# Ternary feed-forward weights made inside the up projections, the second norm kept in SBUF, barriers around the feed-forward stages removed, and w2 read in 1 MB groups

## The edit

Stage 2 no longer makes ternary weights. The host hands w1 and w3 over in 43 contiguous chunks of 128 hidden columns (padded with zeros), and each chunk is loaded in f32 and made ternary in SBUF by the same two VectorE instructions one chunk ahead of the up projections that use it; the first one is made at the head of stage 3. w2 is made ternary during the first 29 chunks of stage 4 and stored. The transposed second norm is copied from PSUM straight into the tile that stage 4 reads. The barriers between stages 3 and 4 and between 4 and 5 are gone, with single waits in their place. Stage 5 reads w2 in groups of four hidden chunks (1 MB), three groups ahead, and takes a group's products token tile by token tile; y is stored by ScalarE's queue.

```diff
 # stage 2, behind each of the 64 passes
-        emit_quant(3)
     prev_tail[0]()
-    emit_quant(len(q_tiles))
...
 # stages 3 and 4: made in SBUF
+    def p4_loads(hc):
+        ring = hc % 2
+        b.w("sync", "dve", wq_done.get((1, hc - 2), 0))
+        wq_ld[(1, hc)] = b.dma("sync", f"d{4 + ring}", w1f[ring][:], t["w1c"][hc])
...
+    def quantize(dst, src, thb):
+        i = b.V.tensor_scalar(gts[:], src, stats[:, thb:thb + 1], None, ALU.is_gt)
...
+        i = b.V.scalar_tensor_tensor(dst, src, stats[:, thb + 1:thb + 2],
+                                     gts[:], ALU.is_lt, ALU.subtract)
...
+    p4_loads(0)
     p3_loads(0)
+    p4_quant(0)
     for q in range(16):
...
-            i = b.V.tensor_copy(x2stg[par][:, g * 1024:(g + 1) * 1024],
-                                PT3[g][:])
+            i = b.V.tensor_copy(x2T3[:, g * 8:(g + 1) * 8, q * 128:(q + 1) * 128],
+                                _r(PT3[g], "p (ec d) -> p ec d", ec=8))
...
-        x2stg_free[par] = dma3(
-            b, "scalar", f"s{2 + par}",
-            _r(t["x2sp"], "(ec p) T -> p ec T", p=128)[:, :, q * 128:(q + 1) * 128],
-            _r(x2stg[par][:], "p (ec d) -> p ec d", ec=16), 4)
-
-    b.barrier(bst)
...
 # stage 4, for each chunk hc, behind its matmuls
+        if hc + 1 < NHC:
+            p4_quant(hc + 1)
+        if hc + 2 < NHC:
+            p4_loads(hc + 2)
+        for k in range(hc * NHC // W2_DONE_AT, min(NHC, (hc + 1) * NHC // W2_DONE_AT)):
+            w2_quant(k)
+            if k + 2 < NHC:
+                w2_load(k + 2)
...
-    b.barrier(bst)
...
 # stage 5
+    HGS = [(h, min(4, NHC - h)) for h in range(0, NHC, 4)]
+    steps = [(tg, fh, g) for tg in range(4) for fh in range(2) for g in range(len(HGS))]
...
-                if hc + 1 < NHC:
-                    p5_w2load(tg, fh, hc + 1)
...
+        if k + 3 < len(steps):
+            p5_w2load(k + 3)
+        if fh == 0 and g == 1 and tg + 1 < 4:
             p5_gload(tg + 1)
...
+        for tb in range(4):
+            if g == 0:
+                b.w("tensor", "dve", ps_free.get(tb, 0))
+            for hc in range(h0, h0 + n):
+                for f2 in range(2):
+                    i = b.T.matmul(PS[tb][:, f2 * 512:(f2 + 1) * 512],
+                                   gwin3[gr][:, hc, tb * 128:(tb + 1) * 128],
...
-            y_store[(tg, tb)] = b.dma("sync", f"s{par}", t["y"][q0:q0 + 128, :],
-                                      xrel[par][:])
...
+            xrel_lastuse[tb] = b.dma("scalar", f"s{tb}", t["y"][q0:q0 + 128, :],
+                                     xrel[tb][:])
```

More of the change, by code:

```diff
@@ L35 @@
 NHC = 43
-HC_LAST = HID - 42 * 128
+HIDP = NHC * 128
 ENGS = ("sync", "gpsimd", "vector", "scalar", "tensor")
@@ L81, with __init__, bf @@
 class Carve:
-    def __init__(self, tensor, total):
+    def __init__(self, tensor, kb0, kb1):
         self.t = tensor
[L84 to L88, removed]
+        self.off = kb0 * 512
+        self.end = kb1 * 512
+    def bf(self, cols):
+        assert self.off + cols <= self.end, (self.off, cols, self.end)
         ap = self.t[:, self.off:self.off + cols]
@@ L91, in take, with f32 @@
         return ap
+    def f32(self, cols):
+        return self.bf(2 * cols).bitcast(F32)
 class Bld:
@@ L157, in emit_program @@
     pa, pb = t["pa"], t["pb"]
-    BFA, FAA = t["BFA"], t["FAA"]
+    SB = t["SB"]
     bst = {}
@@ L171, in emit_program @@
         return
[L173 to L188, removed]
+    ar = Carve(SB, 0, 204)
+    wsb = ar.bf(16 * 2048)
+    xnb = [ar.bf(2048), ar.bf(2048)]
+    xhT = [ar.bf(2048), ar.bf(2048)]
+    sqscr = ar.bf(2048)
+    qks = [ar.bf(1024), ar.bf(1024)]
+    fmstg = [ar.bf(2048), ar.bf(2048)]
+    vstg = [ar.bf(2048), ar.bf(2048)]
+    xin = [ar.f32(2048), ar.f32(2048)]
+    ctile = [ar.f32(128), ar.f32(128)]
+    stile = [ar.f32(128), ar.f32(128)]
+    t1f = [ar.f32(1024), ar.f32(1024)]
+    t2f = [ar.f32(1024), ar.f32(1024)]
+    wtl = [ar.f32(2048), ar.f32(2048)]
+    spscr = ar.bf(2048)
     wsb3 = _r(wsb, "p (ec d) -> p ec d", ec=16)
     sp_tiles = []
[L193 to L199, removed]
+    for mat, acc in (("w1c", 25), ("w3c", 26), ("w2c", 27)):
+        for pc in range(NHC):
+            sp_tiles.append((mat, pc, acc))
     sp_idx = [0]
@@ L209, in emit_spass_tiles @@
             k = sp_idx[0]
-            mat, r0, f0, fw, acc = sp_tiles[k]
-            rows = 128 if mat != "w2T" else min(128, HID - r0)
+            mat, pc, acc = sp_tiles[k]
+            rows, fw = 128, 2048
             slot = k % 2
             b.w("sync", "act", sp_done.get(k - 2, 0))
-            c_ld = b.dma("sync", f"d{4 + slot}", wtl[slot][0:rows, 0:fw],
-                         t[mat][r0:r0 + rows, f0:f0 + fw])
+            c_ld = b.dma("sync", f"d{4 + slot}", wtl[slot][:], t[mat][pc])
             b.w("scalar", f"d{4 + slot}", c_ld)
@@ L480, in emit_program @@
         return
[L482 to L492, removed]
@@ L493, in emit_program @@
-    recro = [fa.take(512), fa.take(512)]
-    mld = b.dma("sync", "d6", masksb[:], t["masks"])
[L497 to L539, removed]
@@ L541, in emit_program @@
-    sqscr2 = [fa.take(2048), fa.take(2048)]
+    ar = Carve(SB, 0, 204)
+    masksb = ar.bf(NSLOT * 8 * 512)
+    kwin = [ar.bf(4096), ar.bf(4096), ar.bf(4096)]
+    vwin = [ar.bf(4096), ar.bf(4096), ar.bf(4096)]
+    qwin = [ar.bf(512), ar.bf(512), ar.bf(512)]
+    PTr = [ar.bf(512) for _ in range(4)]
+    attstg = [ar.bf(512), ar.bf(512)]
+    rb_sb = [ar.f32(512), ar.f32(512)]
+    recro = [ar.f32(512), ar.f32(512)]
+    mld = b.dma("sync", "d6", masksb[:], t["masks"])
     win_free = {}
@@ L690, in emit_program @@
         return
[L692 to L701, removed]
+    x2T = Carve(SB, 0, 64).bf(16 * 2048)
+    ar = Carve(SB, 64, 176)
+    wosb = ar.bf(16 * 2048)
+    attT = [ar.bf(2048), ar.bf(2048)]
+    sqscr = ar.bf(2048)
+    x2tok = ar.bf(2048)
+    xown = [ar.f32(2048), ar.f32(2048)]
+    xpstg = [ar.f32(2048), ar.f32(2048)]
+    a0 = Carve(SB, 176, 204)
+    w1f0, w3f0 = a0.f32(2048), a0.f32(2048)
+    gts = a0.bf(2048)
+    r10, r30 = a0.bf(2048), a0.bf(2048)
+    a1 = Carve(SB, 64, 176)
+    w1f = [w1f0, a1.f32(2048)]
+    w3f = [w3f0, a1.f32(2048)]
+    r1s = [r10, a1.bf(2048)]
+    r3s = [r30, a1.bf(2048)]
+    astg = [a1.bf(2048), a1.bf(2048)]
+    gstg = [a1.bf(2048), a1.bf(2048)]
+    w2f = [a1.f32(2048), a1.f32(2048)]
+    w2rs = [a1.bf(2048), a1.bf(2048)]
+    gwin0 = a1.bf(NHC * 512)
+    x2T3 = _r(x2T, "p (ec T) -> p ec T", ec=16)
     wosb3 = _r(wosb, "p (ec f) -> p ec f", ec=16)
@@ L719, in emit_program @@
     x2tp_done = {}
-    up_freeA = {}
+    x2_tok_done = {}
     def p3_loads(q):
@@ L731, in p3_loads, with p4_quant @@
                            t["x_own"][q * 128:(q + 1) * 128, :])
+    wq_ld = {}
+    wq_done = {}
+    def p4_loads(hc):
+        ring = hc % 2
+        b.w("sync", "dve", wq_done.get((1, hc - 2), 0))
+        wq_ld[(1, hc)] = b.dma("sync", f"d{4 + ring}", w1f[ring][:], t["w1c"][hc])
+        b.w("sync", "dve", wq_done.get((3, hc - 2), 0))
+        wq_ld[(3, hc)] = b.dma("sync", f"d{6 + ring}", w3f[ring][:], t["w3c"][hc])
+    gts_free = [0]
+    def quantize(dst, src, thb):
+        i = b.V.tensor_scalar(gts[:], src, stats[:, thb:thb + 1], None, ALU.is_gt)
+        c = b.sig(i, "dve")
+        b.w("vector", "dve", c)
+        i = b.V.scalar_tensor_tensor(dst, src, stats[:, thb + 1:thb + 2],
+                                     gts[:], ALU.is_lt, ALU.subtract)
+        c = b.sig(i, "dve")
+        b.w("vector", "dve", c)
+        return c
+    r_mm_done = {}
+    def p4_quant(hc):
+        ring = hc % 2
+        b.w("vector", f"d{4 + ring}", wq_ld[(1, hc)])
+        b.w("vector", "pe", r_mm_done.get((1, hc - 2), 0))
+        wq_done[(1, hc)] = quantize(r1s[ring][:], w1f[ring][:], 16)
+        b.w("vector", f"d{6 + ring}", wq_ld[(3, hc)])
+        b.w("vector", "pe", r_mm_done.get((3, hc - 2), 0))
+        wq_done[(3, hc)] = quantize(r3s[ring][:], w3f[ring][:], 19)
+    p4_loads(0)
     p3_loads(0)
+    p4_quant(0)
     for q in range(16):
@@ L756, in emit_program @@
         attT_free[q] = c_mm
-        if P3SUB < 2:
-            continue
         b.w("scalar", "pe", c_mm)
         b.w("vector", "pe", c_mm)
[L761 to L771, removed]
-        ln_stats_psum(b, t, X, sqscr, 0)
[L773 to L778, removed]
+        ln_stats_psum(b, t, X, sqscr, 0)
+        b.w("vector", f"s{par}", xp_free.get(par, 0))
+        i = b.V.tensor_scalar(xpstg[par][:], X[:, 0:2048], stats[:, 2:3],
                               stats[:, 6:7], ALU.subtract, ALU.mult)
@@ L782, in emit_program @@
         b.w("vector", "dve", c)
-        b.w("vector", f"s{par}", xp_free.get(par, 0))
-        i = b.V.tensor_add(xpstg[par][:], tmpf[:], xown[par][:])
+        b.w("vector", f"d{2 + par}", xown_ld[q])
+        i = b.V.tensor_add(xpstg[par][:], xpstg[par][:], xown[par][:])
         cxp = b.sig(i, "dve")
@@ L836, in emit_program @@
[L836 to L841, removed]
```

(239 more changed lines are left out.)

98 lines of the change are left out of this document (14 added, 84 removed).

## The program it belongs to

```python
x = x + layernorm(attn(layernorm(x), Wqkv, Wout))     # x: (4, 4096, 2048) f32, 16 heads of 128, causal, rope
x = x + layernorm(ffn(layernorm(x), w1, w3, w2))

def ternary_quant(w):
    s = mean(abs(w))
    return clip(round(w / s), -1, 1) * s              # forward value

def ffn(x, w1, w3, w2):                               # HIDDEN = 5461
    h1 = einsum('bsd,hd->bsh', x, ternary_quant(w1))
    h3 = einsum('bsd,hd->bsh', x, ternary_quant(w3))
    return einsum('bsh,dh->bsd', silu(h1) * h3, ternary_quant(w2))
```

## Where the time went without the edit

| | |
|---|---|
| median of 3 runs | 6899.23 us (6884.95 to 7127.08) |
| span of the profiled execution, slowest core | 6884.1 us (cores 6859.1 to 6884.1 us); time of that execution: the run of 6884.95 us lies beside it |
| TensorE matmul busy | 4857.2 us, 71% of the span |
| VectorE busy | 2250.7 us, 33% |
| ScalarE busy | 1417.3 us, 21% |
| mean granted TensorE clock of the cores | 0.833 to 0.838 |
| HBM read, written | 729.18 MB, 181.75 MB |

### One profiled run, no edit

How to read it: one execution, slowest core, us unless ns; L and a number is a source line. 1 busy time by engine, 2 the same in 40 slices (tenths; PEclk the granted TensorE clock), 3 DMA queues, 4 the chain that set the end, 5 groups by cost and what they waited for, 6 DMA issues and landing times.

```text
span 6884.1 us, 58985 instructions; the slowest of 8 cores (6859.1 to 6884.1 us)
## 1 busy us (share of the span) xinstructions
PE 4857.2 (71%) x20684; PEld 1972.0 (29%) x20684; DVE 2250.7 (33%) x2417; ACT 1417.3 (21%) x1543; POOL 56.5 (1%) x175
## 2 busy tenths in 40 slices
PE   4765777759954455566579983554999999786566
PEld 2332333324420011111112221222444444333233
DVE  3544555523336655544432222332000000010122
ACT  1221222235311122233345540111000000000000
POOL 0000000000000000000000000000000000000000
PEclk9877888879976677777789996777999999898788
DMA  6455444466445545544433215333222222345544
GB/s 144 134 148 122 145 133 137 144 177 235 154 144 184 188 161 172 183 154 154 170 121 80 72 34 120 92 92 107 56 56 64 56 55 55 110 135 168 170 149 147
DMA packets 763499, 881.28 MB, mean 128 GB/s; under 512 B 538368, under 2 KB 629972, under 8 KB 715302
## 3 DMA queue, kind: packets, MB, share of 16 engines
q1 hardware_dynamic: 552540, 678.95, 31.7%
q10 hardware_dynamic: 177396, 165.01, 7.1%
...
HBM read 729.18 MB, written 181.75 MB: 132 GB/s over the span
## 4 chain that ended last, share of the span: by engine, by line
PE 61%; DVE 17%; DMA 7%; issue 7%; ACT 5%; another core or an unknown queue 2%; SPq 1%; ACTq 1%; DVEq 0%; POOL 0%; POOLq 0%
PE pa L882 9%; PE pb L899 9%; PE pa L372 7%; PE pa L376 6%; PE pb L631 5%; PE pb L627 5%; PE pa L589 4%; PE pa L985 4%; PE pb L985 4%; ACT BFA L601 3%; DVE BFA L528 3%; PE pb L749 2%; PE pa L749 2%; PE pb L660 2%; DVE FAA L390 2%
## 5 line engine op out<-in xcount | busy, mean ns | idle before, releaser
L372 PE MATMUL pa<-BFA 128*128 128x512 bf16 x2560 | 1018.2, 398 | 251.6 <-DMA BFA<-wqkvT 173.5
L627 PE MATMUL pb<-BFA 128*128 128x512 bf16 x1280 | 551.0, 430 | 705.6 <-ACT BFA L601 454.6
L376 PE MATMUL pa<-BFA 128*128 128x512 bf16 x2560 | 1014.5, 396 | 0.0
L601 ACT ACTIVATE BFA<-pa,biascsb 128x1024 bf16<-128x1024 f32 x640 | 705.1, 1112 | 1442.6 <-DVE BFA L528 683.5
L882 PE MATMUL pa<-BFA 128*128 128x512 bf16 (+1 forms) x2752 | 603.0, 380 | 36.7 <-DMA BFA<-r3sp 36.7
L899 PE MATMUL pb<-BFA 128*128 128x512 bf16 (+1 forms) x2752 | 601.0, 379 | 0.0
L985 PE MATMUL pa<-BFA 128*128 128x512 bf16 (+1 forms) x1376 | 365.2, 389 | 259.8 <-DMA BFA<-w2rsp 239.2
L631 PE MATMUL pb<-BFA,ones_b 128*1 128x512 bf16 x1280 | 533.7, 417 | 0.0
L909 DVE SCALAR_TENSOR_TENSOR BFA<-pb,stats,BFA 128x2048 bf16<-128x2048 f32 (+1 forms) x43 | 101.1, 2351 | 1127.9 <-PE pb L899 1127.9
L611 DVE TENSOR_TENSOR BFA<-BFA 128x512 bf16<-128x512 bf16 x512 | 195.2, 422 | 837.1 <-ACT BFA L601 837.0
L589 PE MATMUL pa<-BFA 128*128 128x512 bf16 x1280 | 424.1, 425 | 20.3 <-DMA BFA<-vsp 20.3
...
## 6 DMA issues: line engine op xcount, KB each, us to landing
...
```

The costliest lines, as they stand in the source:

```text
L372: i = b.T.matmul(pa[:, dh * 1024: dh * 1024 + 512], xhT[par][:, ec * 128:(ec + 1) * 128], wsb3[:, ec, dh * 1024: dh * 1024 + 512], start=( ...
L376: i2 = b.T.matmul(pa[:, dh * 1024 + 512: dh * 1024 + 1024], xhT[par][:, ec * 128:(ec + 1) * 128], wsb3[:, ec, dh * 1024 + 512: dh * 1024 + ...
L601: i = b.A.activation(ptv, pa[:, pr * 1024:(pr + 1) * 1024], AF.Exp, bias=bc2, scale=SCL)
L627: i = b.T.matmul(ovb, vwin[ring][:, kt * 128:(kt + 1) * 128], PTr[ptr][:], start=(kt == 0), stop=(kt == KT - 1))
```

## On the chip

Run time went down by 12.2%.

The changed kernel takes 6057.73 us (median; fastest 6049.64), against 6899.23 us before. The ratio is 0.8783, with a 95% interval of 0.8767 to 0.8799. The prediction was 6,090 us. The profiled execution spans 6048.1 us on its slowest core, 836.0 us less than the 6884.1 us before.

A forecast was written before the change was run, and what follows sets the result against it. The prediction took attention to be held up by VectorE's ternary tiles between passes, and TensorE to stay the limit in stage 4. Sum: 6,890 - 560 + 15 - 55 - 200 = 6,090 us, between 5,970 and 6,250.

The forecast's parts named there:

- The ternary work holds up attention, worth 560 us.: Stage 2, attention: with the ternary tiles gone, 371 exponentials take about 1,000 us and not 1,562, giving up 560 us.
- the 684 us that the exponentials lost to the ternary instruction: Attention before the change: time the exponentials lost to the second ternary instruction, 684 us, cited for the stage 2 gain.
- The moved work fits into the up projections.: Stage 4: about 13 us more VectorE work per chunk fits beside 28 us of matmuls; 15 us added for stalls.
- The gaps around stage 4, worth 55 us.: Around stage 4: the 37 us ahead nearly vanish, some 10 of the 35 us behind stay; 55 us saved together.
- Stage 5, the down projection, gives 200 us, with 25 us of stalls left.: Stage 5: 2,752 matmuls need 602 us at stage 4's pace, not 827; with 25 us of stalls, 200 us saved.
- The case in which it would end slower: Stage 4: loads and ternary work starve up projections, 48 us a chunk, 860 us lost, near 6,950 us; slower: chance 0.01.

## Afterwards

### Why the prediction was right

The main cause of the measured outcome is the order of work on VectorE in attention. The ternary tiles made there before stood behind each pass, in front of the next pass's masks and of the reciprocal and, since ScalarE waited to store them, of its exponentials; TensorE waits for all three. These waits of TensorE fell from 745 to 217 us when the tiles left, and attention by 579 us of the kernel's 836. With VectorE's tiles alone put back at their place, without load, store or any wait of ScalarE, attention grew by 436 us. With 263 us of the same work put into the unmasked middle of the long passes, it took 1,532 to 1,544 us on six cores, against 1,529.

- **The ternary work holds up attention, worth 560 us.** Right: 579 us. The way to the number was a pace: 4.2 us an exponential beside the ternary work, 2.1 us in the later passes without it, and 2.6 to 2.7 us, with the work gone, for the 371 that had run beside it. It held. The first 371 now take 976 us, 2.63 us each, and the other 269 take 2.14 us:

```profile
1987.50:2965.00 977.50, 408.09 (x372) 0.86 0.27 66
```

The prediction gave reasons for a pace above 2.1 us (shorter passes, more masks) but no working for its size, so that the size came out this well is in part luck. One row that it leaned on names a carrier that adds little of its own: the 684 us that the exponentials lost to the ternary instruction. ScalarE did wait there, since it issued the stores, and TensorE then waited for the exponentials; but with ScalarE's wait put back on top of VectorE's work attention grew by only 33 us. When ScalarE is released, TensorE waits for the same ternary tiles at the reciprocal.
- **What the runs leave open in attention.** VectorE's work (436 us), ScalarE's wait on top of it (33) and the loads and stores alone (46) make 515 of some 589 us on the median core. For the rest the trace before shows one candidate, which no run tried apart: the third tile of a pass waited for the store of the first, two buffers being all there were. VectorE lost 137 us so in 46 waits. The chain of work that ended last has it, here from 2,110 to 2,122 us; how much of the 137 us lay on that chain was not summed:

```profile
2110.30 1.21 DVE FAA L523
...
2111.61 2.36 DVE BFA L528
...
2114.04 6.62 DMA r1sp<-BFA
...
2120.76 0.94 DVE FAA L523
```

- **The moved work fits into the up projections.** Right, and better than forecast: 15 us were added for stalls, and there were none. TensorE was busy for all 1,189.9 us at a granted clock of 1.00 with VectorE at 557.7 us, 47% of it, and 153 GB/s. While w2 is made as well, VectorE is at 54% and the traffic at 179 GB/s, the forecast being some 180, and TensorE still has no gap:

```profile
4156.00:4960.00 804.00, 804.00 (x3721) 364.41 (x3720) 432.05 (x233) 58.33 (x30) 0.00 (x0) 1.00 0.48 179
```

There VectorE works a chunk ahead of TensorE, so the same instructions that cost 436 us in attention cost nothing.
- **The gaps around stage 4, worth 55 us.** Right in kind, too small: 37 us ahead and 39 us behind, 76 together. The gap behind was read from a window that began at 5,975 us, after the last product of the stage and its store; the last up projection had ended at about 5,962 us.
- **Stage 5, the down projection, gives 200 us, with 25 us of stalls left.** The stage gave 173 us, and the stall was the term mis-sized: 47 us of waits for w2 on the slowest core. The prediction had named the cause, some 5.5 MB of g (what the up projections make for a group of 512 tokens) in front of w2 at each change of the group. Three groups of w2 cover about 20 us (96 matmuls at the 0.22 us of stage 4, an estimate); the DMA engines ran at a share of 1.00 and 311 GB/s there, with the loads of the residual x1 and the stores of the result y in the same window, and TensorE waited up to 20 us at a time. With g asked for in six parts the stage took 29 us less.
- **What the prediction left out in stage 5.** It took the gain from a pace, 2,752 matmuls at 0.2186 us each, and did not say which part of the change brings it. In the trace before SyncE, which asks for w2, waits 148.5 us in 12 waits for the norms behind which it stored y, as this line of its queue shows:

```profile
SPq L128 <- DVE FAA L1013: 148.5, 12, 20.2
```

With that store put back on SyncE's queue the kernel took 80 us more.
- **The case in which it would end slower**, up projections starved by loads and ternary work at some 48 us a chunk, did not come: a chunk took 1,189.9 / 43 = 27.7 us, with 179 GB/s of traffic while w2 was made too, well below the 311 that the core reached in stage 5.

The errors were +19 us in attention, +15 and +21 in and around stage 4, +9 in the tail and -27 in stage 5; their sum is the 37 us between the forecast gain of 800 and the 837 found. The shortfall in stage 5 was covered by small gains elsewhere, so the total is nearer than its parts.
